# Row count of the second slot tile's transposes in a mixture-of-experts kernel: 96 in place of 64

## The edit

The second tile's transpose reads 96 partitions of `xg` in place of 64 and writes 96 columns of PSUM in place of 64, so that a pair of tiles takes 224 columns of a bank in place of 192. The 32 rows beyond the 64 real ones hold zeros: the one clearing of `xg` that was there (64 partitions, the router's columns alone) now takes all columns of both buffers. The two readers of PSUM take the first 192 of each 224 columns, so `xT` is the same. The first `turn_x` also waits for the clearing. `SLOTS`, which goes, was not used.

```diff
+TB = 96
+XW = CA + TB
...
-            pool.memset(xg[CB:P, :, 1, H:RW], 0.0).then_inc(s_xz, 1)
+            pool.memset(xg[CB:P, :, 1, :], 0.0).then_inc(s_xz, 1)
...
-                                     PS[:, b_, 0:2 * CAP].rearrange("p (k n) -> p k n", k=2), ACT.Copy).then_inc(s_xhi, 1)
+                                     PS[:, b_, 0:2 * XW].rearrange("p (k n) -> p k n", k=2)[:, :, 0:CAP], ACT.Copy).then_inc(s_xhi, 1)
...
-                                PS[:, b_, 0:2 * CAP].rearrange("p (k n) -> p k n", k=2),
+                                PS[:, b_, 0:2 * XW].rearrange("p (k n) -> p k n", k=2)[:, :, 0:CAP],
...
+                    pe.wait_ge(s_xz, 1)
                 for k in range(KH):
-                    for c, n in enumerate(ROWS):
-                        o = (k % 2) * CAP + c * CA
+                    for c, n in enumerate((CA, TB)):
+                        o = (k % 2) * XW + c * CA
                         last = nc.tensor.transpose(PS[:, k // 2, o:o + n], xg[0:n, par, c, k * P:(k + 1) * P], ident[0:n, 0:n])
```

More of the change, by code:

```diff
@@ L49 @@
 ROWS = (CA, CB)
-SLOTS = (slice(0, CA), slice(CA, CAP))
+TB = 96
+XW = CA + TB
 TOPK, NG, TOPG = 6, 8, 3
```

## The program it belongs to

```python
E, M = (64, 352)
...
slot = flat * C + jnp.minimum(pos, C - 1)          # C = 192
buf = jnp.zeros((E * C, H), x.dtype).at[slot].set(x[tok]).reshape(E, C, H)
g = jnp.einsum('ech,emh->ecm', buf, Wg)
u = jnp.einsum('ech,emh->ecm', buf, Wu)
out = jnp.einsum('ecm,ehm->ech', jax.nn.silu(g) * u, Wd).reshape(E * C, H)
yk = out[slot].reshape(T, K, H)
y = jnp.sum(yk * topk_w[..., None].astype(yk.dtype), axis=1)
```

## Where the time went without the edit

| | before |
|---|---|
| median of 3 runs | 1238.57 us (1237.19 to 1239.38) |
| the profiled execution's own time | 1237.37 us |
| its span in the profile | 1235.7 us |
| busy share of the span: PE, DVE, ACT, POOL | 95%, 74%, 59%, 42% |
| granted TensorE clock, mean | 0.983 |
| share of the chain that ended last: PE | 82% |
| of it, the transposes of `xg` (L1475) | 9% |

### Profiler output for the unedited kernel

How to read it: one execution, slowest core, us unless ns; L and a number is a source line. 1 busy time by engine, 2 the same in 40 slices (tenths; PEclk the granted TensorE clock), 3 DMA queues, 4 the chain that set the end, 5 groups by cost and what they waited for, 6 DMA issues and landing times.

```text
span 1235.7 us, 24677 instructions
## 1 busy us (share of the span) xinstructions
PE 1172.9 (95%) x7030; PEld 1014.6 (82%) x7031; DVE 917.1 (74%) x2066; ACT 734.7 (59%) x1499; POOL 522.8 (42%) x458
## 2 busy tenths in 40 slices
PE   4999989999996999999999999999999999999982
PEld 4788757999996988888888888888888888888871
DVE  7777645762222588888888888888888888888861
ACT  3222243212221487877878787877878787877851
POOL 4444210027776134444443534444443535444433
PEclk8999989999998999999999999999999999999997
DMA  4553250114453378787878878787887878787837
GB/s 168 160 179 121 86 208 1 51 53 136 143 185 74 99 236 263 237 260 236 245 247 238 259 229 261 239 255 246 246 247 238 260 234 262 238 260 242 248 46 136
DMA packets 70451, 240.06 MB, mean 194 GB/s; under 512 B 13263, under 2 KB 15503, under 8 KB 61518
## 3 DMA queue, kind: packets, MB, share of 16 engines
q1 hardware_dynamic: 38382, 169.60, 41.0%
q0 software_dynamic: 32032, 70.01, 22.8%
HBM read 193.25 MB, written 48.46 MB: 196 GB/s over the span
## 4 chain that ended last, share of the span: by engine, by line
PE 82%; POOL 8%; issue 4%; DVE 2%; DMA 2%; ACT 1%; SPq 0%; POOLq 0%; DVEq 0%; ACTq 0%
PE PS L1533 23%; PE PS L1551 12%; PE PS L1535 11%; PE PS L1475 9%; POOL slot_token L535 7%; PE PS L1554 7%; PE PS L1282 5%; PE PS L1284 4%; PE PS L1283 4%; PE PS L1429 2%; PE PS L1388 1%; PE PS L1339 1%; PE PS L1312 1%; DMA rows<-x_rows 1%; PE PS L1380 1%
## 5 line engine op out<-in xcount | busy, mean ns | idle before, releaser
L1533 PE MATMUL PS<-xT,parts 128*128 128x384 f32 (+1 forms) x1536 | 432.1, 352 | 0.0
L1535 PE MATMUL PS<-xT,parts 128*128 128x192 f32 (+1 forms) x1536 | 386.0, 251 | 0.0
L554 POOL DMA_INDIRECT out<-ot,tokc x128 | 201.0, 1571 | 394.0 <-ACT ot L738 346.1
L1184 DVE TENSOR_TENSOR parts<-raw,parts 128x704 fp32r<-128x704 f32 (+2 forms) x448 | 336.2, 796 | 0.3 <-ACT parts L678 0.3
L678 ACT ACTIVATE parts<-raw 128x704 fp32r<-128x704 f32 (+2 forms) x448 | 299.9, 711 | 5.4 <-PE PS L1429 5.4
L1533 PEld LDWEIGHTS PS<-xT,parts 128*128 128x128 f32 (+1 forms) x1536 | 274.7, 179 | 8.8
L1535 PEld LDWEIGHTS PS<-xT,parts 128*128 128x128 f32 (+1 forms) x1536 | 278.6, 181 | 2.8
L1551 PE MATMUL PS<-parts,actC 128*128 128x512 f32 (+1 forms) x576 | 175.1, 412 | 0.3 <-DVE actC L1227 0.3
L545 POOL DMA_INDIRECT xg<-token_rows,gtok x128 | 144.1, 1126 | 68.1 <-issue 38.5
L535 POOL DMA_INDIRECT slot_token<-tok_id,slot_of x96 | 96.6, 1007 | 137.9 <-DVE slot_of L1110 109.0
L1551 PEld LDWEIGHTS PS<-parts,actC 128*128 128x128 f32 (+1 forms) x576 | 98.1, 188 | 33.0 <-DVE actC L1227 14.8
(11 more groups left out here) (215 smaller groups left out, 1686.3 us busy)
## 6 DMA issues: line engine op xcount, KB each, us to landing
raw<-wgu SPq DMA_DIRECT2D x64, 1408.0 KB, 6.1
raw<-wdA SPq DMA_DIRECT2D x64, 512.0 KB, 6.3
raw<-wdB SPq DMA_DIRECT2D x64, 192.0 KB, 7.9
xrow<-x_rows SPq DMA_DIRECT2D x8, 1024.0 KB, 6.3
token_rows<-rows SPq DMA_DIRECT2D x4, 1152.0 KB, 13.0
raw<-ctxT SPq DMA_DIRECT2D x4, 1024.0 KB, 9.9
out<-xrow SPq DMA_DIRECT2D x8, 512.0 KB, 2.8
out<-fb POOLq DMA_DIRECT2D x8, 512.0 KB, 12.2
```

Of the source, the lines that this page charges most:

```text
L554: pool.indirect_dma_start(out, bass.IndirectOffsetOnAxis(ap=tokc[0:n, c, e:e + 1], axis=0), ot[0:n, par, c, :], None, bounds_check=T - 1, ...
L1184: v.tensor_tensor(w_part(par, 1, lo, n, r), raw[0:r, par * WE + lo:par * WE + lo + n], w_part(par, 0, lo, n, r).bitcast(F32), ALU.subtract ...
L1533: mm(PS[0:r, b0 + u, 0:2 * CAP], w_part(par, 0, lo, r), xT[:, par, k, :, :].rearrange("p t n -> p (t n)"), start=(k == 0), stop=False)
L1535: last = mm(PS[0:r, b0 + u, 0:CAP], w_part(par, 1, lo, r), xT[:, par, k, 0, :], start=False, stop=(k == KH - 1))
```

## Expected

TensorE set the pace before, VectorE would after. TensorE alone would save 63 us, to about 1175 us; limited by VectorE, the vanished wait gives 64 x 0.61 = 39 us less: 1200 us, range 1186 to 1216 us.

## Timing with the edit

New time over old: 0.9658, so faster.

| | before | after |
|---|---|---|
| median of 4 runs | 1237.94 us (1237.19 to 1239.38) | 1195.95 us (1194.49 to 1196.79) |
| ratio to before | | 0.9658, 95% interval 0.9641 to 0.9675 |
| profiled execution's span | 1235.7 us | 1195.1 us |
| eight transposes of one expert, to what follows | 1.78 us | 0.73 us |
| one round of the expert loop (mean of 62) | 12.09 us | 11.42 us |

The kernel became 42 us faster. The round is worked out from the starts of the transposes in the timeline: between the second and the last block 62 rounds took 1180.57 - 431.06 = 749.51 us before and 1140.11 - 431.78 = 708.33 us after, 41.2 us less. So the gain lies in the loop, all but some 0.8 us.

What follows compares the result with a forecast made beforehand.

Steps and rivals of the forecast that it cites:

- the alternation of row counts: Expert loop, eight transposes between gate/up and down products: alternating 128 and 64 rows costs about 1 us a round.
- 0.99 us a round: TensorE's transposes in the expert loop: the saving on TensorE alone, 64 x 0.99 = 63 us, to about 1175 us.
- VectorE becomes the limit: Expert loop after the change: VectorE's round, 10.55 + 2 x 0.43 = 11.41 us, exceeds TensorE's 11.10 us.
- Some 0.3 us a round: Expert loop: the part of each round that turns into TensorE waits once VectorE is the limit.
- 64 rounds of 0.61 us: VectorE's wait for the copy of the transposed rows goes, 0.61 us a round, 39 us less in all.
- The prediction's own two rounds: Expert loop: TensorE's round of 12.09 us before, VectorE's round of 11.41 us after.
- The rival: Transposes slow from something other than 64 rows; 32 more columns add some 6 us, 1245 us; chance of slower 0.03.

## Review

### Why the prediction was right, and where its terms were a little off

The main cause: the kernel before alternated transposes of 128 and of 64 rows, and TensorE paid for each step between the two. The eight transposes of an expert took 1.78 us, and take 0.73 us with 128 and 96 rows: 1.05 us less in each round of a loop in which TensorE had no idle time. The round shrank by only 0.66 us (12.09 to 11.42), because VectorE's round comes next. 62 rounds make 41.2 us, and the measured time fell by 42.0 us, from 1237.94 to 1195.95 us.

- Where the time lay. It was predicted that the alternation of row counts costs about 1 us a round, read from eight transposes of 128 rows elsewhere in the trace, 0.79 us. That held, and three kernels show it is the rows. With the same transposes of 128 and 64 rows sorted into two groups, the block took 0.92 us and the kernel 1195.83 us. With an ordinary product in place of the second transpose, 64 rows and 96 columns took 1286.85 us, 96 rows and 64 columns 1203.00 us; of the 1.42 us between their blocks the columns are 0.34 us at most, by estimate. The Trainium skill ("TensorEngine Tiling (Array Packing)", Key Properties) says that changing the tiling mode drains TensorE, and under Available Configurations it lists tiles of 128, 64 and 32 rows. Blocks of 0.73 us with 128 and 96 rows and of 1.78 us with 128 and 64 agree with both, but no run shows the mode itself: what TensorE does in the step stays open.
- What it was worth on TensorE. Predicted 0.99 us a round, measured 1.05. The estimate was taken from eight transposes of 128 columns, and four of the new ones have 96, which fits the 0.06 us; it wasn't tried apart.
- What limits the rest. It was predicted that VectorE becomes the limit with a round of 10.55 us of work and two waits of 0.43 us for a silu, 11.41 us; the round measured is 11.42 us. That VectorE is the limit held; that the sum came within 0.02 us is in part luck. It leaves out 0.06 us a round of short gaps of VectorE that no wait accounts for, and the work itself fell to 651.02 / 62 = 10.50 us; the two cancel. Exchanging two VectorE steps, so that one of these waits is filled, changed nothing with the old transposes (1237.97 us, 0.9995 of before) and saved 14.4 us with the new ones (1181.52 us). So TensorE set the round before, and VectorE sets it after. The share of the chain that ended last is no proof of it: with the old transposes sorted by row count, the round is the same 11.43 us and VectorE waits for nothing but the silu in it, and yet 81% of that chain is TensorE.
- What was given back. Some 0.3 us a round were predicted to turn into waits of TensorE. It is 1.05 - 0.66 = 0.39 us, nearly all of it between the second and the third part of the down product (1.14 us before, 1.50 us after), while TensorE waits for the low part of the activation from VectorE. The list of waits shows only 11.7 us of it, 0.19 us a round.
- The term that was mis-sized. The sum took 64 rounds of 0.61 us, the mean wait of VectorE for the transposed rows. The whole wait went, but it was worth more than its idle time: an operation of VectorE that doesn't wait starts 0.05 us before the end of the one ahead of it, and from the start of that one to its own start the distance shrank from 0.90 to 0.23 us. The round fell by 0.66 us. The prediction's own two rounds, 12.09 - 11.41 = 0.68 us, didn't agree with its 0.61 us and were nearer. With them the sum would have been 64 x 0.68 = 43.5 us less, 1195 us, in place of 1200; 1195.95 us were measured, inside the range of 1186 to 1216 us.
- The rival. The prediction's other outcome, 1245 us, was that something other than the 64 rows makes the transposes slow, so that the 32 more columns would only add some 6 us. The 1203.00 us with 96 rows and still 64 columns rule that out. The larger clearing is one instruction of 1.05 us on GpSimd, ahead of the loop.

### What to carry to other kernels

Look at the starts of neighbouring TensorE instructions, not at their mean durations: here small transposes with half the rows took longer in alternation than full ones do, and padding the rows with zeros, or sorting the instructions by their row count, gave the same 42 us. Before counting the whole saving of the engine that sets the pace, add up the busy time and the unavoidable waits of the next engine for one round: that sum, 11.41 us here, came close to the new round of 11.42 us, though two errors of 0.05 and 0.06 us cancelled in it. Take what a wait is worth from the starts of the operations on its two sides, 0.67 us here, and not from its idle time, 0.61 us. To see which engine sets a round, shorten one wait of the other engine in both kernels; a wait that only moves to another line is no limit. The engine that the chain of work names is only a hint where the ends of instructions are modelled: the kernel with sorted transposes has a chain of 81% TensorE, and VectorE's round.

### What the runs showed that was not expected

Sorting the old transposes was as good as padding them (1195.83 against 1195.95 us), though TensorE's block stays 0.19 us longer: with VectorE as the limit, that difference is hidden in a shorter wait for the low part (1.27 us from the second to the third part of the down product, against 1.50 us). With an ordinary product in place of the transpose, the alternation costs about as much as with transposes: a pair took 792.86 - 792.27 = 0.59 us or, later in the block, 0.65 us with 64 rows, against 0.28 us with 96. Of the 0.31 to 0.37 us between them an estimated 0.09 us at most are the 32 more columns; with transposes it is 1.05 / 4 = 0.26 us a pair.
